# Layer 0 in four groups of two graphs instead of three of 2, 4 and 2; bias of the graph layer as a product with one row; expert biases in one fp32r pass; banks two for z and three for y

## The chip, the cores and the metric

One Trainium2 chip, all 8 cores, each with 8 of the 64 graphs and all the weights; nothing passes between the cores. Each core has TensorE (PE), VectorE (DVE), ScalarE (ACT), GpSimd (POOL) and SyncE (SP, which here only issues transfers). The metric is device microseconds of the slowest core.

## The reference, cut to what matters

There are 64 graphs of 128 nodes with 128 features. Two layers follow each other, each with a graph part and a feed-forward part with 8 experts:

```python
def _L0_gnn_ref(x, adj, eps, W1, b1, W2, b2):
    aggregated = jnp.einsum('bnm,bmd->bnd', adj, x)
    h = (1.0 + eps) * x + aggregated
    h = jax.nn.relu(h @ W1 + b1)                    # 128 -> 256
    return h @ W2 + b2                              # 256 -> 128
def _L0_ffn_ref(x, Wg, bg, W1, b1, W2, b2):
    _, idx = jax.lax.top_k(x @ Wg + bg, K)          # 2 of 8 experts, weight 1 each
    mask = jax.nn.one_hot(idx, E, dtype=x.dtype).sum(axis=-2)
    ...
    h = jax.nn.gelu(jnp.einsum('td,edh->teh', xf, W1) + b1[None], approximate=False)   # H = 256
    y = jnp.einsum('teh,ehd->ted', h, W2) + b2[None]
    out = jnp.einsum('ted,te->td', y, mf)
...
x = x + _L0_gnn_ref(_layernorm(x, axis=-1), adj, ...)
x = x + _L0_ffn_ref(_layernorm(x, axis=-1), ...)
x = x + _L1_gnn_ref(_layernorm(x, axis=-1), adj, ...)   # 5 small node groups out of nodes 0..24, two graph convolutions
x = x + _L1_ffn_ref(_layernorm(x, axis=-1), ...)        # 8 experts of 128 -> 128 -> 128, top 2 by softmax
```

## The kernel before

Everything of a core stays on chip between the first loads and the last stores. The order of each engine is written out by hand: the main loop runs over `STEPS`, one step for each group of graphs and expert, and the tables `PE_PLACES`, `ACT_PLACES`, `DVE_PLACES` (name of a piece of work, its group, step, part of the step) say what else stands in between; step -1 is what stands ahead of the loop. `POOL_PLACES` is GpSimd's order. Each engine works off its list in order; semaphores join them.

A step of layer 0 (kind 0) is one expert for one group, with two halves of the hidden layer. A half step on PE is `z_mm` (three passes of 32-bit reduced precision, fp32r: high part of the weights by high part of x, high by low, low by high) and `y_mm` of the step two before (`LAG = 2`; fp32 products of 128 columns, each in two passes in the trace). ACT applies gelu to a z bank and writes `hid`; DVE multiplies y with the expert's weight of each token and adds it to the running sum (`acc`), one 128x128 instruction per graph. Layer 0 has `SIZES = (2, 4, 2)`, so steps 0 to 7, 8 to 15 and 16 to 23. Layer 1 has steps 24 to 39 (kind 1: the tokens 25 to 127 of four graphs packed on three blocks, 384 columns) and 40 to 47 (kind 2: the tokens 0 to 24, which alone take part in layer 1's graph layer, 256 columns).

Banks of PSUM: three for z (`Z_RING`), two for y (`Y_RING`), and pa, pb, pc for all else. z of a chunk waits for the gelu `Z_RING` chunks back, y of a step for the accumulation `Y_RING` steps back:

```python
if q >= Z_RING:
    pe.wait_ge(s["gelu_done"], q - Z_RING + 1)
...
if i >= Y_RING:
    pe.wait_ge(s["acc_done"], 2 * (i - Y_RING + 1))
```

Ahead of the experts of a group of layer 0 come its graph layer and its choice of experts: `stats0` (layer norm statistics on DVE, the power -0.5 on GpSimd), `norm0`, `eye` (adj plus 1 + eps on the diagonal), `agg0` (aggregation), `hid0` and `hid0_end`, `x1`; then `stats1`, `norm1`, `xt0` (transpose; the high part is ACT's copy, the low part, `xt_lo`, DVE's remainder), `score0` (PE's scores, then DVE's `pick`: the two best of eight), `rows0` (the weights transposed) and `b2mix0` (bias: weights by a block-diagonal table `b2_diag`), `b2add0`. `split` n cuts a piece of 512 columns of the experts' first weights into a high part on ACT and a low part on DVE. The bias of the graph layer is added to x_in by GpSimd (`x_b2_add`), and `x1` waits for that. `warm` are idle products that keep PE going; `block_turn` and `block_tok` (the selection products) prepare layer 1's adjacency.

Of the kernel before, what the change touches and what calls it, by code (L numbers as in the profile page):

```python
# [20 lines left out]
SIZES = (2, 4, 2)  # L21
GROUPS = len(SIZES)
FROM = [sum(SIZES[:n]) for n in range(GROUPS)]

# [1048 lines left out]
```

## Time and profile before

| | |
|---|---|
| median of 3 runs | 132.5 us (131.78 to 132.7) |
| the profiled execution | 132.35 us |
| its span, slowest core (core 7) | 130.0 us, others 128.2 to 129.4 |
| granted clock, mean | 1.000 on cores 0, 2, 3, 4; 0.987 on core 7, 0.982 on core 6 |
| busy of core 7: PE, DVE, ACT, POOL | 119.5, 89.4, 53.2, 19.8 us |

The span is from the first to the last instruction of a core; 2.35 us of the execution's time lie around it. Busy time of PE overlaps its own next instruction, as matmuls are pipelined; for what a matmul costs, the distance to the next one's start is the better reading. All rows are of core 7, where nothing else is said.

### The profile page before, as it was taken

To read this page: it belongs to the slowest core of one execution; us is meant where nothing else is said; L and a number is where in the kernel's file an instruction comes from. 1 tells how busy PE (TensorE), PEld (TensorE's weight loads), DVE (VectorE), ACT (ScalarE), POOL (GpSimd) and SP (SyncE) were. 2 spreads that over 40 slices of the span, in tenths; PEclk is the share of its full clock that TensorE was granted. 3 is DMA by queue.
4 is the path that set the end of the run, shared out by engine and by line. 5 is a ranking of instruction groups with operands and counts; after the bars stand their busy time and mean duration, and the time that the engine had idled before them with its cause. 6 is when DMAs were issued, how large, how long until landed. Compare 5 with 4: busy or idle time off the path is not lost.

```text
span 130.0 us, 2492 instructions; the slowest of 8 cores (128.2 to 130.0 us)
## 1 busy us (share of the span) xinstructions
PE 119.5 (92%) x853; PEld 105.5 (81%) x853; DVE 89.4 (69%) x364; ACT 53.2 (41%) x106; POOL 19.8 (15%) x29
## 2 busy tenths in 40 slices
PE   6493899999999999999999999999999999997991
PEld 4282549997996899999999799977899799886880
DVE  0627766999656553835366999879998448899772
ACT  4033243774743654444435346441532054334240
POOL 2306700500002200000003230402420000222000
PEclk9999779999999999999999999999999999999999
DMA  5899999600000000000000000000000001000101
GB/s 116 131 285 301 306 324 329 222 21 0 0 5 0 3 8 16 5 0 0 0 0 8 4 20 8 0 0 8 5 3 0 0 19 47 0 0 0 61 5 40
DMA packets 4563, 7.47 MB, mean 57 GB/s; under 512 B 530, under 2 KB 2600, under 8 KB 4424
## 3 DMA queue, kind: packets, MB, share of 16 engines
q1 hardware_dynamic: 4408, 7.23, 19.3%
q8 instruction: 7, 0.11, 0.4%
q10 hardware_dynamic: 144, 0.10, 0.3%
q14 instruction: 4, 0.03, 0.1%
HBM read 6.59 MB, written 0.52 MB: 55 GB/s over the span
## 4 chain that ended last, share of the span: by engine, by line
PE 77%; DVE 10%; issue 6%; DMA 2%; POOL 2%; ACT 1%; DVEq 0%; POOLq 0%
PE y L797 31%; PE z L775 8%; PE z L777 8%; PE z L776 8%; DVE out_r L534 3%; PE pc L909 2%; DMA x_in<-in_x 2%; POOL rstd L470 2%; PE pb L820 2%; PE pc L820 2%; PE pc L827 2%; PE y L943 2%; DVE stats L576 1%; PE pa L868 1%; DVE normed L587 1%
## 5 line engine op out<-in xcount | busy, mean ns | idle before, releaser
L797 PE MATMUL y<-stage,hid 128*128 128x128 f32 x384 | 56.0, 277 | 1.4 <-DVE out_r L534 1.2
L389 ACT ACTIVATE hid<-z,tiny 128x256 f32<-128x256 f32 (+2 forms) x72 | 38.6, 544 | 40.3 <-PE z L777 40.3
L797 PEld LDWEIGHTS y<-stage,hid 128*128 128x128 f32 x384 | 50.6, 191 | 5.2 <-issue 3.6
L775 PE MATMUL z<-xt_hi,w_hi 128*128 128x256 f32 (+2 forms) x72 | 28.9, 402 | 0.0
L534 DVE SCALAR_TENSOR_TENSOR x<-y,chosen,x 128x128 f32<-128x128 f32 x58 | 17.7, 345 | 14.6 <-PE y L797 14.4
L777 PE MATMUL z<-xt_hi,w_lo 128*128 128x256 f32 (+2 forms) x72 | 23.0, 320 | 0.0
L776 PE MATMUL z<-xt_lo,w_hi 128*128 128x256 f32 (+2 forms) x72 | 22.9, 318 | 0.0
L470 POOL TENSOR_TENSOR rstd<-var_eps,pow_half 128x2 f32<-128x2 f32 (+3 forms) x11 | 9.1, 824 | 57.1 <-DVE var_eps L581 57.0
L534 DVE SCALAR_TENSOR_TENSOR out_r<-y,share,out_r 128x128 f32<-128x128 f32 x48 | 13.6, 343 | 3.8 <-PE y L797 3.3
L775 PEld LDWEIGHTS z<-xt_hi,w_hi 128*128 128x128 f32 x72 | 13.8, 191 | 1.7 <-issue 0.9
L777 PEld LDWEIGHTS z<-xt_hi,w_lo 128*128 128x128 f32 x72 | 13.6, 188 | 0.7
L776 PEld LDWEIGHTS z<-xt_lo,w_hi 128*128 128x128 f32 x72 | 13.8, 192 | 0.0
L943 PE MATMUL y<-warm 128*128 128x256 bf16 x55 | 8.8, 315 | 1.1 <-DVE warm L745 1.1
L943 PEld LDWEIGHTS y<-warm 128*128 128x128 bf16 x55 | 5.8, 111 | 3.2 <-DVE warm L745 1.1
L534 DVE SCALAR_TENSOR_TENSOR out_c<-y,share,out_c 128x128 f32<-128x128 f32 x16 | 4.9, 346 | 1.3 <-PE y L797 1.0
L576 DVE BATCH_NORM_STATS2 stats<-x_in 128x6 f32<-128x128 f32 x8 | 1.8, 282 | 5.0 <-DMA x_in<-in_x 5.0
L503 POOL TENSOR_TENSOR fw<-pow_base,fw 128x5 f32<-128x5 f32 x1 | 1.2, 1166 | 25.7 <-DVE fw L720 25.7
L380 ACT ACTIVATE w_hi<-stage 128x512 fp32r<-128x512 f32 x6 | 3.8, 626 | 2.5 <-DMA stage<-in_e_w 2.5
L713 DVE TENSOR_TENSOR w_lo<-stage,w_hi 128x512 fp32r<-128x512 f32 x6 | 4.0, 685 | 0.0
L489 POOL TENSOR_TENSOR power<-pow_base,exponent 128x3 f32<-128x3 f32 (+1 forms) x3 | 2.4, 805 | 8.7 <-DVE exponent L637 8.7
L587 DVE TENSOR_SCALAR normed<-x_in,mean_var,rstd 128x128 f32<-128x128 f32 x8 | 2.7, 390 | 1.4 <-POOL rstd L470 1.4
L810 PE MATMUL pc<-adj,normed 128*128 128x128 f32 x8 | 1.2, 288 | 2.6 <-DVE normed L587 2.6
(170 smaller groups left out, 139.2 us busy)
## 6 DMA issues: line engine op xcount, KB each, us to landing
stage<-in_e_w SPq DMA_DIRECT2D x12, 256.0 KB, 8.5
late_in<-in_late SPq DMA_DIRECT2D x1, 1408.0 KB, 13.6
out_rest<-out_r SPq DMA_DIRECT2D x2, 192.0 KB, 1.9
gnn<-in_gnn SPq DMA_DIRECT2D x1, 320.0 KB, 6.0
x_in<-in_x SPq DMA_DIRECT2D x2, 128.0 KB, 5.4
adj<-in_adj SPq DMA_DIRECT2D x2, 128.0 KB, 5.1
x_in<-in_x SPq DMA_DIRECT2D x1, 256.0 KB, 6.6
adj<-in_adj SPq DMA_DIRECT2D x1, 256.0 KB, 7.1
```

What stands on the lines that cost most here:

```text
L380: return nc.scalar.activation(dst, src, ACT.Copy)
L389: nc.scalar.activation(hid[:, q % HID_RING, 0:w], z[q % Z_RING][:, 0:w], ACT.Gelu, bias=bias)\
L470: nc.gpsimd.tensor_tensor(rstd[k][:, at], var_eps[k][:, at], pow_half[:, 0:at.stop - at.start], ALU.pow)\
L534: return V.scalar_tensor_tensor(out=to, in0=y[i % Y_RING][rows, j * P:(j + 1) * P], scalar=weights_of[kind][rows, b, e:e + 1], in1=src[row ...
L587: last = V.tensor_scalar(normed[k][:, b, :], src[:, b, :], mean_var[k][:, b, 0:1], rstd[k][:, b:b + 1], ALU.subtract, ALU.mult)
L713: V.tensor_tensor(w_lo[:, at], stage[:, i, :], w_hi[:, at].bitcast(F32), ALU.subtract)\
L775: mm(dst, w_hi[:, cols], xt_hi[kind][:, span], start=True, stop=False)
L776: mm(dst, w_hi[:, cols], xt_lo[kind][:, span], start=False, stop=False)
L777: mm(dst, w_lo[:, cols], xt_hi[kind][:, span], start=False, stop=True).then_inc(s["z_ready"], 1)
L797: last = mm(y[i % Y_RING][:, j * P:(j + 1) * P], hid[:, q % HID_RING, j * P:(j + 1) * P], stage[:, piece, at:at + P], start=(c == 0), stop ...
L820: mm(hid0_bank(n, c)[:, 0:g], g0_w1[:, c * P:(c + 1) * P], agg0_t[:, 0:g], start=True, stop=True)\
L943: mm(y[1][:, 0:2 * P], warm[:, 0:P], warm[:, :], start=True, stop=True)
```

## The change

Layer 0 has four groups of two graphs, so 32 steps; layer 1's steps are now 32 to 47 and 48 to 55. The loads of x and adj are cut the same way, and the graph layer's weights come as two transfers of 128 KB and one row, instead of one of 320 KB with the bias repeated over 128 partitions. GpSimd no longer adds the bias to x_in: a product of a row of ones with the bias row starts the accumulation of x1 in PSUM. `agg0_t` and `hid0_t` have two buffers. The experts' weights of each token are written two times (layer 0, where they are 0 or 1) or three times (layer 1) side by side in `weights`, zeroed at the start; one transpose gives 64 or 96 rows, and one fp32r pass over them multiplies high and low parts of weights and bias table, stacked along the rows: `b2_part` holds the high part, its low part in the second 32 rows is DVE's (`b2_rest`), `rows_rest` is the low part of layer 1's weights. z has two banks, y three. All four tables are new (below).

```diff
-SIZES = (2, 4, 2)
-GROUPS = len(SIZES)
-FROM = [sum(SIZES[:n]) for n in range(GROUPS)]
+SIZE = 2
+GROUPS = B // SIZE
+GROUP_COLS = SIZE * P
...
-Z_RING = 3
+Z_RING = 2
 HID_RING = 8
-Y_RING = 2
+Y_RING = 3
...
-WARM = (14, 10, 4, 5, 4, 6, 6, 6)
+WARM = (14, 10, 4) + (2,) * 9
...
+TERMS = (2, 3)
+STACK = PACK * E
...
-    ("warm", 0, -1, 0), ("agg0", 0, -1, 0), ("warm", 1, -1, 0), ("hid0", 0, -1, 0), ("hid0_end", 0, -1, 0),
...
+    ("warm", 0, -1, 0), ("warm", 1, -1, 0), ("agg0", 0, -1, 0), ("warm", 2, -1, 0), ("hid0", 0, -1, 0),
...
-        agg0_t = sb("agg0_t", [P, T])
-        hid0_t = sb("hid0_t", [P, HALVES, T])
+        agg0_t = sb("agg0_t", [P, 2, GROUP_COLS])
+        hid0_t = sb("hid0_t", [P, 2, HALVES, GROUP_COLS])
...
+        weights = [sb(f"weights{k}", [P, len(BLOCKS[k]), TERMS[min(k, 1)], PACK, E]) for k in range(3)]
+        rows_t = [sb(f"rows_t{k}", [TERMS[min(k, 1)] * STACK, len(BLOCKS[k]), P], F32R) for k in range(3)]
...
-        bank = ((pa, pc, pb), (pa, pa), (pb,))
...
+        bank = ((pa, pc, pb, pa), (pc, pc), (pb,))
...
             load_group(0)
-            sp.dma_start(gnn0[:, :], a["gnn0"]).then_inc(s["gnn0_loaded"], 16)
+            sp.dma_start(g0_w1[:, :], a["g0_w1"]).then_inc(s["w1_loaded"], 16)
             load_group(1)
+            sp.dma_start(g0_w2[:, :, :], a["g0_w2"]).then_inc(s["w2_loaded"], 16)
+            load_group(2)
             load_piece(0)
             load_piece(W1_PIECES)
             load_piece(1)
-            load_group(2)
+            load_group(3)
...
+            def b2_high(_):
+                act.wait_ge(s["b2_loaded"], 16)
+                copy(b2_part[:, :, :], b2_diag[:, :, :]).then_inc(s["b2_hi"], 1)
...
-            def x_b2_add(n):
-                pool.wait_ge(ln[0]["normed"], n + 1)
-                if n == 0:
-                    pool.wait_ge(s["gnn0_loaded"], 16)
-                nc.gpsimd.tensor_tensor(x_in[:, gs(n), :], x_in[:, gs(n), :], wide(g0_b2[:, :], 1, SIZES[n]), ALU.add)\
-                    .then_inc(s["x_b2_done"], 1)
...
+            nc.gpsimd.memset(ones[:, :], 1.0).then_inc(s["ones_set"], 1)
...
+            for k in range(3):
+                nc.gpsimd.memset(weights[k][:, :, :, :, :], 0.0).then_inc(s["weights_zero"], 1)
...
             def x1_add(n):
                 dve.wait_ge(s["x1_ps"], n + 1)
-                dve.wait_ge(s["x_b2_done"], n + 1)
...
+            def rows_rest(k, n):
+                low = slice((TERMS[1] - 1) * STACK, TERMS[1] * STACK)
+                dve.wait_ge(ex[k]["rows_t"], n + 1)
+                V.tensor_tensor(rows_t[k][low, n, :], bank[k][n][low, 0:P], rows_t[k][low, n, :].bitcast(F32), ALU.subtract)\
+                    .then_inc(ex[k]["rows_lo"], 1)
+
+            def b2_rest(_):
+                dve.wait_ge(s["b2_hi"], 1)
+                low = slice(STACK, 2 * STACK)
+                V.tensor_tensor(b2_part[low, :, :], b2_diag[low, :, :], b2_part[low, :, :].bitcast(F32), ALU.subtract)\
+                    .then_inc(s["b2_split"], 1)
...
             def x1_mm(n):
+                if n == 0:
+                    pe.wait_ge(s["ones_set"], 1)
+                    pe.wait_ge(s["b2_row_loaded"], 16)
+                pe.wait_ge(s["hid0_done"], n * HALVES + (HALVES if n else 1))
+                mm(bank[0][n][:, 0:GROUP_COLS].rearrange("p (b d) -> p b d", b=SIZE), ones[:, :], wide(g0_b2[:, :], 1, SIZE),
+                   start=True, stop=False)
                 pe.wait_ge(s["hid0_done"], n * HALVES + HALVES)
...
-                pe.wait_ge(ex[k]["rows_t"], n + 1)
+                pe.wait_ge(ex[k]["rows_lo" if k else "rows_t"], n + 1)
                 if k == 0 and n == 0:
-                    pe.wait_ge(s["b2_loaded"], 16)
-                mm(bank[k][n][:, 0:width(k, n)], rows_t[0:count, at, :],
-                   b2_diag[0:count, 1 if k else 0, 0:width(k, n)], start=True, stop=True).then_inc(ex[k]["b2_ps"], 1)
+                    pe.wait_ge(s["b2_split"], 1)
+                layer = 1 if k else 0
+                mm(bank[k][n][:, 0:width(k, n)], rows_t[k][:, n, :], b2_part[0:TERMS[layer] * STACK, layer, 0:width(k, n)], start=True, stop=True).then_inc(ex[k]["b2_ps"], 1)
```

PE, the start of the program up to the first z, before (agg_t and hid_t are `agg0_t` and `hid0_t`, gnn the graph layer's weights, tiny holds the identity):

```order
L943 MATMUL y<-warm 128x256 x9
L827 MATMUL pa<-gnn,hid_t 128x128 x4
L810 MATMUL pc<-adj,normed 128x128 x4
L943 MATMUL y<-warm 128x256 x4
L820 MATMUL pc<-agg_t,gnn 128x512
L820 MATMUL pb<-agg_t,gnn 128x512
L943 MATMUL y<-warm 128x256 x6
L840 MATMUL pa<-tiny,normed 128x128 x2
L827 MATMUL pc<-gnn,hid_t 128x128 x8
L775 MATMUL z<-xt_hi,w_hi 128x256
```

The same place after:

```order
L868 MATMUL pa<-g_w,hid_t 128x128 x4
L842 MATMUL pc<-adj,normed 128x128 x2
L984 MATMUL y<-warm 128x256 x8
L849 MATMUL pc<-agg_t,g_w 128x256 x2
L984 MATMUL y<-warm 128x256 x8
L881 MATMUL pa<-tiny,normed 128x128 x2
L984 MATMUL y<-warm 128x256 x2
L861 MATMUL pc<-g_b,ones 128x256
L868 MATMUL pc<-g_w,hid_t 128x128 x4
L807 MATMUL z<-xt_hi,w_hi 128x256
```

The four graphs of group 1 had their aggregation, a hidden layer of 512 columns and x1 ahead of the first z; now there are two graphs there, with the one-row product ahead of x1, and the next groups follow within the loop.

DVE, from group 0's x1 to the remainder `xt_lo` that the first z waits for, before:

```order
L608 TENSOR_TENSOR x<-pa,x_in 128x256
L576 BN_STATS stats<-x_in 128x6 x2
L579 BN_AGGR mean_var<-stats 128x2 x2
L581 TENSOR_SCALAR var_eps<-mean_var 128x2
L576 BN_STATS stats<-x 128x6 x2
L579 BN_AGGR mean_var<-stats 128x2 x2
L581 TENSOR_SCALAR var_eps<-mean_var 128x2
L587 TENSOR_SCALAR normed<-x,mean_var,rstd 128x128 x2
L713 TENSOR_TENSOR w_lo<-stage,w_hi 128x512
L587 TENSOR_SCALAR normed<-x_in,mean_var,rstd 128x128 x2
L597 SCALAR_TENSOR_TENSOR adj<-tiny,eps_col,adj 128x256
L615 TENSOR_TENSOR xt_lo<-pa,xt_hi 128x256
```

The same place after:

```order
L625 TENSOR_TENSOR x<-pa,x_in 128x256
L620 TENSOR_TENSOR gate_part<-tiny,gate_part 128x2x8
L594 BN_STATS stats<-x 128x6 x2
L597 BN_AGGR mean_var<-stats 128x2 x2
L599 TENSOR_SCALAR var_eps<-mean_var 128x2
L745 TENSOR_TENSOR w_lo<-stage,w_hi 128x512
L605 TENSOR_SCALAR normed<-x,mean_var,rstd 128x128 x2
L594 BN_STATS stats<-x_in 128x6 x2
L597 BN_AGGR mean_var<-stats 128x2 x2
L599 TENSOR_SCALAR var_eps<-mean_var 128x2
L615 SCALAR_TENSOR_TENSOR adj<-tiny,eps_col,adj 128x256
L632 TENSOR_TENSOR xt_lo<-pa,xt_hi 128x256
```

The statistics of x1 (x) come ahead of those of the next group now, and the `w_lo` split moved up; the next group's statistics and adj still stand ahead of `xt_lo`.

DVE, in the loop around the new remainder `b2_rest`, after:

```order
L666 TENSOR_TENSOR weights<-order,sorted_order 128x2x16
L605 TENSOR_SCALAR normed<-x,mean_var,rstd 128x128 x2
L695 TENSOR_TENSOR b_part<-b_diag,b_part 32x1024
L594 BN_STATS stats<-x_in 128x6 x2
L597 BN_AGGR mean_var<-stats 128x2 x2
L599 TENSOR_SCALAR var_eps<-mean_var 128x2
L576 TENSOR_TENSOR x<-pa,x 128x256
L745 TENSOR_TENSOR w_lo<-stage,w_hi 128x512
L552 SCALAR_TENSOR_TENSOR x<-y,weights,x 128x128
L615 SCALAR_TENSOR_TENSOR adj<-tiny,eps_col,adj 128x256
L552 SCALAR_TENSOR_TENSOR x<-y,weights,x 128x128 x2
L605 TENSOR_SCALAR normed<-x_in,mean_var,rstd 128x128 x2
```

Before, these places held, behind the first choice of experts:

```order
L648 TENSOR_TENSOR chosen<-order,sorted_order 128x16
L587 TENSOR_SCALAR normed<-x,mean_var,rstd 128x128 x4
L713 TENSOR_TENSOR w_lo<-stage,w_hi 128x512 x2
L534 SCALAR_TENSOR_TENSOR x<-y,chosen,x 128x128
L615 TENSOR_TENSOR xt_lo<-pc,xt_hi 128x512
L534 SCALAR_TENSOR_TENSOR x<-y,chosen,x 128x128 x2
L673 TENSOR_TENSOR block<-block,tiny 128x512
L677 TENSOR_REDUCE degree<-block 128x4
L678 TENSOR_SCALAR no_degree<-degree 128x4
L679 TENSOR_TENSOR safe_degree<-degree,no_degree 128x4
L534 SCALAR_TENSOR_TENSOR x<-y,chosen,x 128x128
```

The low part of the bias table and the statistics of group 3 stand ahead of the bias addition (x<-pa,x) and of the split that the z of step 4 needs; the first accumulation (x<-y,weights,x) comes behind them.

## Rows read from the trace of the kernel before

**Rows 1.** First page: the span; busy us of each engine, share of the span, instructions.
```profile
span 130.0 us, 2492 instructions; the slowest of 8 cores (128.2 to 130.0 us)
...
PE 119.5 (92%) x853; PEld 105.5 (81%) x853; DVE 89.4 (69%) x364; ACT 53.2 (41%) x106; POOL 19.8 (15%) x29
```

**Rows 2.** PE's instructions in order of time: start us, us, engine, line, operation.
```profile
21.25 0.36 PE L775 MATMUL z<-xt_hi,w_hi 128*128 128x256 f32 x1
...
85.39 0.42 PE L775 MATMUL z<-xt_hi,w_hi 128*128 128x384 f32 x1
...
116.21 0.36 PE L775 MATMUL z<-xt_hi,w_hi 128*128 128x256 f32 x1
```

**Rows 3.** The chain of waits: start us, us, what.
```profile
10.34 1.46 POOL rstd L470
```

**Rows 4.** Windows: stretch and its length, busy us of each engine, granted clock.
```profile
11.00:12.00 1.00, 0.00 (x0) 0.00 (x0) 0.18 (x1) 0.20 (x1) 1.00 (x2) 1.00 1.06 296
...
15.00:16.00 1.00, 0.94 (x2) 0.50 (x2) 0.50 (x4) 0.17 (x1) 0.83 (x2) 0.50 1.00 296
...
22.00:24.00 2.00, 2.00 (x20) 1.90 (x20) 1.86 (x12) 1.62 (x4) 0.18 (x1) 1.00 0.92 273
...
88.00:90.00 2.00, 1.80 (x12) 1.48 (x11) 1.90 (x9) 0.58 (x1) 0.85 (x1) 1.00 0.05 13
118.00:120.00 2.00, 1.16 (x10) 0.79 (x8) 1.83 (x11) 0.92 (x3) 0.00 (x0) 1.00 0.00 0
```

**Rows 5.** Spans of the cores.
```profile
core 3: 128.5 us, clock 1.000
```

**Rows 6.** The chain of waits within stages B and C.
```profile
22.55 0.69 PE y L943 x6
...
31.15 0.43 PE pb L820 x2
31.58 0.62 PE pa L868 x2
...
34.37 0.44 PE y L797 x4
35.17 0.44 PE y L797 x4
...
48.24 0.23 PE z L775
...
48.94 0.89 PE y L797 x8
...
101.32 0.84 PE pa L868 x2
```

**Rows 7.** DVE's instructions in order of time; in brackets idle time before and releaser.
```profile
8.76 0.87 DVE L576 BATCH_NORM_STATS2 stats<-x_in 128x6 f32<-128x128 f32 x4 [2.70 <-DMA x_in<-in_x]
...
13.25 0.41 DVE L608 TENSOR_TENSOR x<-pa,x_in 128x256 f32<-128x256 f32 x1
...
31.55 0.18 DVE L624 TENSOR_TENSOR score_b<-pc,tiny 128x32 f32<-128x32 f32 x1
...
33.59 0.19 DVE L648 TENSOR_TENSOR chosen<-order,sorted_order 128x32 f32<-128x32 f32 x1
```

**Rows 8.** PE's weight loads in order of time (PEld).
```profile
31.51 0.29 PEld L868 LDWEIGHTS pa<-b_diag,rows_t 16*128 16x128 f32 x2 [0.33 <-issue]
...
95.72 0.73 PEld L890 LDWEIGHTS pb<-norm_tok,normed 100*128 100x128 f32 x4
```

**Rows 9.** Groups by line and form: count, busy us, mean ns, idle before.
```profile
L389 ACT ACTIVATE hid<-z,tiny 128x256 f32<-128x256 f32 x40 | 18.6, 473 | 18.9 <-PE z L777 18.9
...
L713 DVE TENSOR_TENSOR w_lo<-stage,w_hi 128x512 fp32r<-128x512 f32 x6 | 4.0, 685 | 0.0
```

**Rows 10.** First page, transfers: count, KB each, us from issue to landing.
```profile
x_in<-in_x SPq DMA_DIRECT2D x2, 128.0 KB, 5.4
...
x_in<-in_x SPq DMA_DIRECT2D x1, 256.0 KB, 6.6
```

More of the change, by code:

```diff
@@ L143, in gs @@
 def gs(n):
-    return slice(FROM[n], FROM[n] + SIZES[n])
+    return slice(n * SIZE, (n + 1) * SIZE)
 def ms(m):
@@ L187, in program @@
         tiny = sb("tiny", [P, sum(size(shape) for shape in TINY.values())])
-        gnn0 = sb("gnn0", [P, sum(size(shape) for shape in GNN0.values())])
+        g0_w1 = sb("g0_w1", [P, HALVES * P])
+        g0_w2 = sb("g0_w2", [P, HALVES, P])
+        g0_b2 = sb("g0_b2", [1, P])
+        ones = sb("ones", [1, P])
         middle = sb("middle", [P, sum(size(shape) for shape in MIDDLE.values())])
         late_in = sb("late_in", [P, sum(size(shape) for shape in LATE.values())])
-        v = {**views(tiny, TINY), **views(gnn0, GNN0), **views(middle, MIDDLE), **views(late_in, LATE)}
-        ident, g0_w1, g0_w2, g0_b1, g0_b2 = (v[n] for n in ("ident", "g0_w1", "g0_w2", "g0_b1", "g0_b2"))
+        v = {**views(tiny, TINY), **views(middle, MIDDLE), **views(late_in, LATE)}
+        ident, g0_b1 = (v[n] for n in ("ident", "g0_b1"))
         gate_w, gate_b, rank, eps_in = (v[n] for n in ("gate_w", "gate_b", "rank", "eps"))
@@ L354, in _ @@
                 sp.wait_ge(s["acc_done"], 2 * L0_END[n])
-                for b in range(FROM[n], FROM[n] + SIZES[n]):
+                for b in range(n * SIZE, (n + 1) * SIZE):
                     h, at = b // PACK, b % PACK * CORE
@@ L358, in _ @@
                     sp.dma_start(x2c[at:at + CORE, h, :], core).then_inc(x2c_loaded[h], 16)
-                for b in range(FROM[n], FROM[n] + SIZES[n]):
+                for b in range(n * SIZE, (n + 1) * SIZE):
                     if b % PACK:
@@ L393, in agg0, with hid0 @@
                 act.wait_ge(s["agg0_ps"], n + 1)
-                if n:
-                    act.wait_ge(s["hid0_ps"], n * HALVES)
-                copy(agg0_t[:, 0:SIZES[n] * P], bank[0][n][:, 0:SIZES[n] * P]).then_inc(s["agg0_done"], 1)
+                if n >= 2:
+                    act.wait_ge(s["hid0_ps"], (n - 1) * HALVES)
+                copy(agg0_t[:, n % 2, :], bank[0][n][:, 0:GROUP_COLS]).then_inc(s["agg0_done"], 1)
             def hid0_half(n, c):
-                g = SIZES[n] * P
-                if n:
-                    act.wait_ge(s["x1_ps"], n)
-                act.wait_ge(s["hid0_ps"], n * HALVES + c + 1)
-                nc.scalar.activation(hid0_t[:, c, 0:g], hid0_bank(n, c)[:, 0:g], ACT.Relu, bias=g0_b1[:, c:c + 1])\
+                if n >= 2:
+                    act.wait_ge(s["x1_ps"], n - 1)
+                act.wait_ge(s["hid0_ps"], n * HALVES + (HALVES if n else c + 1))
+                nc.scalar.activation(hid0_t[:, n % 2, c, :], hid0_ps(n, c), ACT.Relu, bias=g0_b1[:, c:c + 1])\
                     .then_inc(s["hid0_done"], 1)
+            def hid0(n):
+                for c in range(HALVES if n else 1):
+                    hid0_half(n, c)
             def xt(k, n):
@@ L534, in add @@
                         return V.scalar_tensor_tensor(out=to, in0=y[i % Y_RING][rows, j * P:(j + 1) * P],
-                                                      scalar=weights_of[kind][rows, b, e:e + 1], in1=src[rows, b, :],
+                                                      scalar=weights[kind][rows, n, 0, j, e:e + 1], in1=src[rows, b, :],
                                                       op0=ALU.mult, op1=ALU.add)
@@ L921, in conv_mm @@
                 for q in range(PAIRS):
-                    last = mm(pc[:, q * P:(q + 1) * P], norm_t[:, q, :], supp[:, q, :], start=True, stop=True)
+                    last = mm(pa[:, q * P:(q + 1) * P], norm_t[:, q, :], supp[:, q, :], start=True, stop=True)
                 last.then_inc(s["conv_ps"], 1)
@@ L1020, in layout @@
         "g0_b1": v["L0_gnn_b1"].reshape(2, P).T,
-        "g0_b2": rows("L0_gnn_b2"),
+        "g0_b2": v["L0_gnn_b2"].reshape(1, P),
         "gate_w": np.stack([v["L0_ffn_Wg"], v["L1_ffn_router_w"].T], axis=1),
@@ L1061 @@
         found = {**layout({**values, "x": values["x"][mine], "adj": values["adj"][mine]}), **constants()}
-        for together, fields in (("tiny", TINY), ("gnn0", GNN0), ("middle", MIDDLE), ("late", LATE)):
+        for together, fields in (("tiny", TINY), ("middle", MIDDLE), ("late", LATE)):
             found[together] = np.concatenate([found.pop(name).reshape(P, size(shape))
```

151 lines of the change are left out of this document (75 added, 76 removed), and 62 rows, old and new, of tables (ACT_PLACES, DVE_PLACES, PE_PLACES, POOL_PLACES).

## The prediction

> **What bounds the kernel now.** I read the first page of the profile first. TensorE (PE) is busy in 92% of the span, VectorE (DVE) in 69%, ScalarE (ACT) in 41% [rows 1]. PE is the bound on the average, so I looked at where it is not. I cut the span at three places in PE's list of instructions [rows 2]: the first product with expert weights (z) at 21.25 us, the z at 85.39 by which the feed-forward part of layer 0 has ended, and the first z of the last kind of step at 116.21. Stage A is 21.25 us, B 64.14, C 30.82, and D 13.79 to the span's end at 130.0.
>
> *A is a chain of latencies.* Group 1 has four graphs. The chain of waits goes through its x, its statistics, a power on GpSimd (1.46 us for four columns), four normalisations, the aggregation, its hidden layer and its x1, and only then z [rows 3]. Core 7 pays more than the others: PE stands still from 10.8 to 13.4, and the granted clock then reads 0.50, the lower level of 1.2 GHz [rows 4]. Core 3, at a clock of 1.000, has a span of 128.5 [rows 5]. So the low clock costs some 1.5 us, on the core that sets the time.
>
> *B is PE's own work.* A half step with two graphs (three z passes of 0.12, then two y products) comes every 0.80 us, of which y is 0.44; with four graphs z is 3 x 0.235 and y 0.89, together 1.595 [rows 6]. 32 x 0.80 + 16 x 1.595 = 51.1. With the steps put in between (scores, transposes, biases, group 2's graph layer, two rounds of idle products, the first of layer 1) I count 63, against 64.1 measured. Hardly anything waits.
>
> *C and D have holes.* C holds the graph layer of layer 1, a chain over PE, ACT and DVE, and DVE is busy 1.90 of 2 us where PE gets 1.80. In D, DVE works off the last choice of experts, and PE gets 1.16 of 2 us [rows 4]: y has two banks and waits until DVE has emptied one.
>
> **The change, stage by stage.** The sum is made against the profiled execution: 132.35 us at a span of 130.0, so 2.35 lie around the span; the median shown, 132.5, is within 0.15 of it.
>
> *A.* Group 1 now has two graphs; groups 2 and 3 come behind the first z. The x of group 1 landed at 8.7 (DVE waited for it until 8.76 [rows 7]) with 832 KB of the queue up to its end; now it is 512 KB. The queue then moved about 250 KB a us, so I put it at 7.5. Statistics for two graphs take half of four's, 1.0 with gaps; the power half of 1.46, 0.7; two normalisations 0.6, adj 0.5, aggregation 0.45, done at 10.75. The addition x1 of group 0, at 13.25 before [rows 7], waited for GpSimd's bias pass and for group 1's normalisations; without the pass it starts at 10.3. Its statistics, power and normalisation (1.0, 0.8, 0.6 with a split beside) end at 13.2, the transpose and ACT's copy at 13.9; but DVE has group 2's statistics and adj (0.9 + 0.5) ahead of the remainder, so xt_lo ends at 14.9. PE meanwhile does the hidden layer (0.86 from 11.3), idle products, and x1 of group 1 with its bias (1.5 from 13.6). First z at **15.2**, -6.05. The low clock came behind the 2.6 us hole; ahead of z I find no hole over 1 us now. If it stays, 1.5 comes back.
>
> *B.* Narrower z: 16 half steps of 1.595 become 32 of 0.80: +0.1, rounded to 0.2. One more group's graph layer inside: aggregation 0.45, hidden layer 2 x 0.43 [rows 6], x1 0.89: +2.2. Two rounds of six idle products leave the loop: 2 x 0.69 [rows 6], -1.4. The selection products move to C: -0.86. Two more small transposes: +0.2.
> The experts' biases in fp32 have a tax of their own: over 16 rows one took 0.62 where a 128-row product of the same 256 columns took 0.43 [rows 6]; PE's weight load came after 0.33 of idle there, while one with 100 rows had none [rows 8]. Two of 256 columns and one of 512 are 0.62 + 0.62 + 1.05 = 2.3. They become four single passes over 64 rows: 0.12 each bare, 0.3 with the tax. I take 0.3, as 64 rows are still part of the array: 1.2, so -1.1.
> The graph bias is now a product with one row: bounds 0.43 and 0.62; I take 0.62, nearest to the 16 rows; two in the loop, +1.2. (The Trainium skill, TensorE: Matmul & The Clock Gate, section Why this matters for your kernels, says that a single product of 32 rows takes the time of one of 128. The trace has 0.62 against 0.43; by the page's rule the sum would be 1.1 lower.) PE's own work in B: +0.45.
>
> DVE is the question in B. With three y banks y of step i-2, in PE's step i, waits for the accumulation of step i-5. By y in step 9, DVE must have done, from xt_lo on: three layer-norm statistics (2.7), three splits (2.1 at 0.685 [rows 9]), three pairs of normalisations (1.8), two x1 (0.8), adj (0.5), two choices of experts (2 x 2.2, the 31.55 to 33.78 of a choice before [rows 7]), the new remainder of 32x1024 (1.3, twice a split), bias (0.4), xt_lo (0.4), layer 1's block (1.75 and 1.0), fuse (0.4) and ten accumulations at 0.30 (3.0): 20.5 us, ready at 35.4 to 35.8. PE's own work to that place is 20.2, at 35.4. They are level; before, DVE was busy 1.86 of 2 us in that region without holding PE up [rows 4]. Bounds for the stalls of B: 0.4 (this place alone) and 5 (all that DVE gains there shows: 1.3, one more choice 2.2, layer-norm overheads 1.5). I take 2.0, since later DVE has half its time free. B: 64.14 + 0.45 + 2.0 = **66.6**.
>
> ACT gets 96x1024 more, about 1.1, and idles 18.9 us before 40 activations [rows 9]: hidden; without that cover 1.1. GpSimd gets memsets of 1056 columns ahead of its first power at 4.4, done by 2.5, and loses three bias passes: nothing. SP's queue gets four more issues of 0.4; the pieces land well ahead of their steps, the last bias table (now 384 KB) by 17, its step at 21.
>
> *C.* Two bias products of 0.84 [rows 6] become passes of 0.18, with 96 rows like 100 untaxed: -1.3. Selection +0.86. Remainders of 32 rows on DVE, where it is full: +0.4, bounds 0 and 0.7. The third y bank lets PE run on over DVE's bursts: PE's own work in C counts 28.4 of 30.8, so 0 to 2.4 is to be had; I take 1.2, as the other half is the graph layer's chain. C: 30.8 - 0.85 - 0.45, **29.5**.
>
> *D.* Bias 0.62 to 0.2, -0.4; with three banks most of the 1.1 of holes near 119 goes, -1.0 (bounds 0 and 1.1). D: **12.4**.
>
> 15.2 + 66.6 + 29.5 + 12.4 = 123.7, 6.3 less than 130.0: **126.0 us**.
>
> **Rivals.**
> *DVE becomes the bound in B.* All 5 us stall y, 3 more than taken: **129.0**. For: the level count at step 9. Against: from the middle of B DVE has slack, and y may run two steps ahead.
>
> *Transfers bound the front.* 128 KB took 5.4 us from issue, 256 KB 6.6 [rows 10]. If the smaller ones land no earlier than the large, x of group 1 comes at 8.7 as before and z starts at 16.5: **127.3**. (The Trainium skill, DMA: Bandwidth & Descriptors, section Measured, says to batch transfers to 1 MiB, small ones being far from peak; this change cuts 256 and 320 KB to 128. The rows have the same direction, not the size.)
>
> *Slower: two z banks.* A half step's z may start only when ACT has finished the one two back. Two half steps are 1.61; z 0.36, activation 0.47 [rows 9] and hand-overs of about 0.2 leave 0.6, and a side copy of ACT (0.4 to 0.6) eats that. If each of B's 64 half steps waited 0.10, the gain of 6.3 would be gone; at 0.14 it is 126.0 + 9.0 = **135.0**. Against: ACT waits 0.47 per activation for PE, and side copies stand beside a third of them.
>
> *No stall.* The 2.0 of B does not come, and the third bank gives 1 more in C: **123.0**.
>
> *The single pass saves nothing:* B's 1.1, C's 1.3 and D's 0.4 come back, 128.8.
>
> **How the numbers follow.** Forecast 126.0, own range 124 to 128: 0.58. DVE bound 0.14, transfers 0.08, no stall 0.11, pass saves nothing 0.03, two z banks 0.04, and 0.02 for what I don't see. From 122.5 to 130 holds all but the last two and the tails of the others, about 0.85. Within 1% (1.3 us, about what a measurement of this kernel can tell from no change) is 131.0 to 133.7, which DVE bound and late transfers reach together: 0.06; slower 0.05; faster 0.89.
>
> **What would show it.** First z at 14.5 to 16.5, no 0.50 clock on the slowest core; half steps at 0.80; the experts' bias passes at 0.3 or less, the one-row product at 0.62; PE idle in front of y with DVE named, 2 us in all between 25 and 50; B 66 to 67, C 29 to 30, D 12 to 13. I am wrong if z waits for ACT in the loop, if z starts after 18, or if C stays at 31 because the graph chain alone sets it.

## The result and the profile after

The changed kernel took 124.25 us (median of 4 runs, 124.12 to 124.35), the kernel before 132.6 (4 runs, 131.78 to 133.19): ratio 0.937, 95% interval 0.932 to 0.943. The forecast was 126.0 with a range of 122.5 to 130.0. All rows below are of one execution of 124.12 us, and of core 6 where no other is named. 1.8 us of its time lie around its span, where the kernel before had 2.35.

The first page, and under it the three cuts that answer to [rows 2], from PE's instructions in order of time:

```profile
span 122.3 us, 2667 instructions; the slowest of 8 cores (121.8 to 122.3 us)
...
PE 116.8 (96%) x900; PEld 109.0 (89%) x900; DVE 92.8 (76%) x381; ACT 58.6 (48%) x128; POOL 19.1 (16%) x32
```

```profile
16.42 0.37 PE L807 MATMUL z<-xt_hi,w_hi 128*128 128x256 f32 x1
...
81.39 0.42 PE L807 MATMUL z<-xt_hi,w_hi 128*128 128x384 f32 x1
...
110.04 0.36 PE L807 MATMUL z<-xt_hi,w_hi 128*128 128x256 f32 x1
```

| stage | before | forecast | after |
|---|---|---|---|
| A, to the first z | 21.25 | 15.2 | 16.42 |
| B, layer 0 | 64.14 | 66.6 | 64.97 |
| C | 30.82 | 29.5 | 28.65 |
| D, to the span's end | 13.79 | 12.4 | 12.26 |
| around the span | 2.35 | 2.35 | 1.8 |

The core that ends last is the one whose first z starts last, as behind its first z every core takes nearly the same time: 108.7 to 108.9 us on the eight cores before, 105.9 to 106.0 after. So the changed kernel gained 4.8 of its 7.7 us of span ahead of the first z of the slowest core (21.25 before, where the other cores had 19.45 to 20.65; 16.42 after, others 15.83 to 16.29), and 2.8 behind it.

PE's busy time fell by only 2.7 us, the span by 7.7: what went is mostly time in which PE stood still (a hole, in what follows). PE's whole list of waits is now this (what it waited for, us in total, times, longest):

```profile
PE y L984 <- DVE warm L777: 1.1, 1, 1.1
PE y L829 <- DVE out_r L552: 0.5, 1, 0.5
PE pa L881 <- DVE normed L605: 0.3, 1, 0.3
PE pa L842 <- DVE normed L605: 0.3, 1, 0.3
PE pa L861 <- ACT hid_t L417: 0.2, 1, 0.2
```

The windows that answer to [rows 4] (stretch, its length, busy us of PE, PEld, DVE, ACT, POOL, granted clock, DMA share, GB/s). From 88 to 90 PE has 2.00 of 2 where it had 1.80; the last window lies in D, where the choice of experts made the largest holes before (1.16 of 2):

```profile
88.00:90.00 2.00, 2.00 (x14) 1.77 (x13) 1.86 (x8) 1.04 (x2) 0.00 (x0) 1.00 0.01 4
...
112.00:114.00 2.00, 1.59 (x14) 1.35 (x13) 1.83 (x11) 0.55 (x3) 0.00 (x0) 1.00 0.00 0
```

PE on the way to the first z (start us, us, engine, line, operation, idle before and releaser):

```profile
6.64 0.71 PE L842 MATMUL pa<-adj,normed 128*128 128x128 f32 x4 [0.28 <-DVE normed L605]
...
9.18 0.67 PE L861 MATMUL pa<-g_b,ones 1*128 1x256 f32 x2 [0.23 <-ACT hid_t L417]
9.78 1.16 PE L868 MATMUL pa<-g_w,hid_t 128*128 128x128 f32 x8
...
14.30 0.44 PE L881 MATMUL pa<-tiny,normed 128*128 128x128 f32 x2 [0.30 <-DVE normed L605]
14.57 0.38 PE L984 MATMUL y<-warm 128*128 128x256 bf16 x2
14.88 0.69 PE L861 MATMUL pc<-g_b,ones 1*128 1x256 f32 x2
15.51 1.16 PE L868 MATMUL pc<-g_w,hid_t 128*128 128x128 f32 x8
```

And DVE, the places that answer to [rows 7] and the place in step 9 that the forecast named:

```profile
10.98 0.42 DVE L625 TENSOR_TENSOR x<-pa,x_in 128x256 f32<-128x256 f32 x1 [0.98 <-PE pa L868]
...
15.42 0.42 DVE L632 TENSOR_TENSOR xt_lo<-pa,xt_hi 128x256 fp32r<-128x256 f32 x1
...
21.13 1.22 DVE L695 TENSOR_TENSOR b_part<-b_diag,b_part 32x1024 fp32r<-32x1024 f32 x1
...
35.35 0.34 DVE L552 SCALAR_TENSOR_TENSOR x<-y,weights,x 128x128 f32<-128x128 f32 x1
```

The first wait in PE's list stands ahead of the first idle product. In the loop no z waits for ACT and no y for DVE until 114.06. The first z waits for PE itself: xt_lo is there at 15.84, but x1 of group 1, with its one-row product, runs to 16.42. The small products (rows of 1, 64 and 96) beside [rows 6] and [rows 8]:

```profile
22.88 0.38 PE L908 MATMUL pa<-b_part,rows_t 64*128 64x256 f32 x1
23.19 0.71 PE L829 MATMUL y<-stage,hid 128*128 128x128 f32 x4
...
84.86 0.45 PE L908 MATMUL pc<-b_part,rows_t 96*128 96x384 f32 x1
85.14 0.34 PE L807 MATMUL z<-xt_hi,w_hi 128*128 128x384 f32 x1
```

### The profile page after: what moved, and what is told of

It is laid out like the page before. It is cut to its first block, busy times and chain, and to the rows that moved or that the text cites. A ratio compares the mean times of both kernels' runs of the same rounds, so it can differ in the third digit from the quotient of the medians.

```text
span 122.3 us, 2667 instructions; the slowest of 8 cores (121.8 to 122.3 us)
## 1 busy us (share of the span) xinstructions
PE 116.8 (96%) x900; PEld 109.0 (89%) x900; DVE 92.8 (76%) x381; ACT 58.6 (48%) x128; POOL 19.1 (16%) x32
## 4 chain that ended last, share of the span: by engine, by line
PE 84%; DVE 7%; DMA 3%; POOL 2%; issue 2%; ACT 0%; DVEq 0%; POOLq 0%
PE y L829 34%; PE z L807 9%; PE z L809 9%; PE z L808 9%; DMA x_in<-in_x 3%; PE pa L950 2%; PE pa L868 2%; POOL rstd L492 2%; PE pa L849 1%; DVE out_r L552 1%; PE pa L861 1%; PE pb L941 1%; DVE normed L605 1%; PE pa L941 1%; PE pa L842 1%
## 5 line engine op out<-in xcount | busy, mean ns | idle before, releaser
L404 ACT ACTIVATE hid<-z,tiny 128x256 f32<-128x256 f32 (+1 forms) x88 | 42.9, 492 | 38.6 <-PE z L809 38.3
L807 PE MATMUL z<-xt_hi,w_hi 128*128 128x256 f32 (+1 forms) x88 | 32.9, 374 | 0.0
L809 PE MATMUL z<-xt_hi,w_lo 128*128 128x256 f32 (+1 forms) x88 | 25.8, 293 | 0.0
L808 PE MATMUL z<-xt_lo,w_hi 128*128 128x256 f32 (+1 forms) x88 | 25.7, 292 | 0.0
L492 POOL TENSOR_TENSOR rstd<-var_eps,pow_half 128x2 f32<-128x2 f32 (+2 forms) x13 | 10.0, 766 | 60.5 <-DVE var_eps L599 60.5
L552 DVE SCALAR_TENSOR_TENSOR x<-y,weights,x 128x128 f32<-128x128 f32 x58 | 17.5, 345 | 2.4 <-PE y L829 2.2
L808 PEld LDWEIGHTS z<-xt_lo,w_hi 128*128 128x128 f32 x88 | 16.9, 192 | 0.0
L552 DVE SCALAR_TENSOR_TENSOR out_r<-y,weights,out_r 128x128 f32<-128x128 f32 x48 | 13.8, 344 | 0.3
L552 DVE SCALAR_TENSOR_TENSOR out_c<-y,weights,out_c 128x128 f32<-128x128 f32 x16 | 4.4, 344 | 0.2 <-PE y L829 0.2
L597 DVE BATCH_NORM_AGGREGATE mean_var<-stats 128x2 f32<-128x6 f32 x26 | 3.2, 166 | 0.5
```

Source lines behind the costliest of these rows:

```text
L404: nc.scalar.activation(hid[:, q % HID_RING, 0:w], z[q % Z_RING][:, 0:w], ACT.Gelu, bias=bias)\
L492: nc.gpsimd.tensor_tensor(rstd[k][:, at], var_eps[k][:, at], pow_half[:, 0:at.stop - at.start], ALU.pow)\
L552: return V.scalar_tensor_tensor(out=to, in0=y[i % Y_RING][rows, j * P:(j + 1) * P], scalar=weights[kind][rows, n, 0, j, e:e + 1], in1=src[ ...
L597: V.bn_aggr(mean_var[k][:, b, :], stats[k][:, b, :]).then_inc(ln[k]["moments"], 1)
L807: mm(dst, w_hi[:, cols], xt_hi[kind][:, span], start=True, stop=False)
L808: mm(dst, w_hi[:, cols], xt_lo[kind][:, span], start=False, stop=False)
```

## The experiments

The times are medians of four sessions, each with the kernel before beside it. It took 131.6 in the first (banks back, fp32 biases, GpSimd's bias, three remainders) and in the second (banks alone, second hole, one remainder, early row), 132.7 in the third (hole back, both holes, piece first), 132.5 in the last (fewer idle products). The changed kernel itself stood in none of them; it took 124.25 where the kernel before took 132.6. A difference to it is therefore one between sessions. The time behind the first z (span less the z's start) doesn't depend on how the front of a core went, so each difference is also given by it:

| kernel | behind the first z, its eight cores, us |
|---|---|
| before; with both holes filled | 108.7 to 108.9; 108.7 to 109.0 |
| before, two and three banks | 107.9 to 108.0 |
| changed; with the hole back | 105.9 to 106.0; 105.9 to 106.0 |
| changed, fp32 biases | 108.6 to 108.7 |
| changed, GpSimd's bias for groups 1 to 3 | 104.7 to 104.8 |
| changed, one more remainder | 106.6 to 106.7 |
| changed, old banks | 125.5 to 127.2, one core 133.3 |

**Two y banks again.** The theory to test was that the new orders need the third bank.

```diff
-Z_RING = 2
+Z_RING = 3
-Y_RING = 3
+Y_RING = 2
```

> The changed kernel with the banks as before: three for z, two for y, all else as changed. By the prediction's terms the third y bank gave 1.2 us in C (bounds 0 and 2.4) and 1.0 in D, and in B nothing was lost by the second z bank: so this kernel should take 124.25 + 2.2 = about 126.4 us, with PE's idle time in front of y back, DVE named. Rival: the new orders alone keep y from waiting, and the banks hardly matter: 124.0 to 124.6. Rival of the slower kind: two z banks cost something in each half step, then this kernel is faster in B than the changed one.

Measured: 151.64 us, ratio to before 1.149 (1.142 to 1.156). All three forecasts missed; the loss is 27.4 us where 2.2 was the most. Seven cores have spans of 141.3 to 143.2 at 0.987 or more, core 0 has 149.6 at 0.932. On core 1 (141.3) PE's waits in front of y are:

```profile
PE y L829 <- DVE x L552: 9.2, 9, 1.7
PE y L829 <- DVE out_r L552: 5.3, 5, 1.9
PE y L829 <- ACT hid L404: 1.8, 3, 0.7
```

16.3 us of the 19 by which this core is longer than in the changed kernel are there, 14.5 of them with DVE named. It isn't that DVE is too slow, as its own rows on that core show:

```profile
55.88 0.42 DVE L576 TENSOR_TENSOR x<-pb,x 128x256 f32<-128x256 f32 x1 [3.75 <-PE pb L908]
56.34 0.61 DVE L552 SCALAR_TENSOR_TENSOR x<-y,weights,x 128x128 f32<-128x128 f32 x2
```

DVE stands still for 3.75 us: next in its list is a bias addition, whose product PE issues at 55.47 (L908), and the accumulations that would empty the y banks are queued behind it. PE then stands 1.25 in front of y at 57.10 for these accumulations. So the two lists have places that fit only when PE may be three y banks ahead; with two, each engine waits for what stands further down in the other's list. On core 0 the granted clock is also at 0.50 from 110 to 120, behind a stretch where PE was busy 3.43 of 5 us; that core has 6 to 8 us more than the others, so of the 27 some 19 are waits and the rest goes with the low clock.

**Two and three banks in the kernel before,** with the old orders (`Z_RING = 2`, `Y_RING = 3`, nothing else).

> The kernel before with z in two banks and y in three, all orders as they were. Theory from the first runs: the third y bank pays where PE waits for DVE to empty one, and in the old orders that is only C and D. In the trace of before PE waits in front of y for some 2 us in these stages; the bank gives back 0.5 to 2 of them, so 130 to 131 us beside some 131.8. Rival 1: no change (within 0.4 us), the holes are the graph chain's. Rival 2: two z banks cost in the old orders, since steps of four graphs have a gelu of 512 columns (0.7 us and more) for each z of 0.7: slower, 134 or more.

Measured: 131.44, ratio 0.996 (0.992 to 1.001). The 1.2 us for which PE waited in front of y are gone from its list, 0.4 in front of z for ACT has come, and the spans are 127.4 to 129.0 where they were 128.2 to 130.0. By the times the bank alone is worth 0.5, which the interval doesn't separate from nothing. The traces separate it: behind the first z every core is 0.6 to 1.0 faster. Stage by stage on core 1, B is 64.15 as before, C 31.18 (0.36 more) and D 12.62 (1.17 less). So in the old orders the bank gives 1.2 in D and nothing in C, where the forecast had put 1.2 as well.

**Expert biases in fp32 again.**

```diff
-  rows_t[k][:, n, :], b2_part[0:TERMS[layer] * STACK, layer, 0:width(k, n)]
+  rows_t[k][:, n, :], b2_diag[0:STACK, layer, 0:width(k, n)]
```

(and without `b2`, `rows1`, `rows2` on ACT and DVE, which make high and low parts)

> The changed kernel with the experts' biases again as fp32 products, over 32 rows, without the high and low parts on ACT and DVE. PE's price by the rows: 256 columns 0.62 against 0.31, five times, 384 columns 0.84 against 0.28 or 0.35, twice: 1.6 + 1.0 = +2.6 us, if all of it lies on PE's path: 126.9. Rival: the remainders on DVE (1.22 and three of 0.36) and ACT's copies cost as much as the pass saves, since they stand on the chain: then within 0.5 of 124.25.

Measured: 126.92, ratio 0.962 (0.958 to 0.967), 2.7 more than the changed kernel, and 2.7 more behind the first z, as expected. This is net of the remainders that DVE no longer makes. Over 32 rows an fp32 bias of 256 columns goes from 22.96 to the next product at 23.58, 0.62.

**GpSimd's bias again for groups 1 to 3,** the one-row product for group 0 alone.

```diff
+            def x_b2_add(n):
+                pool.wait_ge(ln[0]["normed"], n + 1)
+                nc.gpsimd.tensor_tensor(x_in[:, gs(n), :], x_in[:, gs(n), :], wide(g0_b2w[:, :], 1, SIZE), ALU.add)\
+                    .then_inc(s["x_b2_done"], 1)
...
             def x1_mm(n):
                 if n == 0:
-                mm(bank[0][n][:, 0:GROUP_COLS].rearrange("p (b d) -> p b d", b=SIZE), ones[:, :], wide(g0_b2[:, :], 1, SIZE),
-                   start=True, stop=False)
+                    mm(bank[0][n][:, 0:GROUP_COLS].rearrange("p (b d) -> p b d", b=SIZE), ones[:, :],
+                       wide(g0_b2[:, :], 1, SIZE), start=True, stop=False)
```

> The changed kernel, but the graph bias of groups 1 to 3 is added to x_in by GpSimd again (0.72 each), only group 0 keeps the product with one row. The product took 0.63 on PE. Theory: all three are on PE's path, so -1.9 us, 122.4, unless x of group 1 is then bound by xt_lo: the first z came at 16.42 and xt_lo ended at 15.84, so one of the three is worth 0.58 at most. Rival: GpSimd's pass slows DVE beside it (one normalisation took 0.74 instead of 0.34 beside a power before) and holds back the power of the next norm, so the gain is under 1 us: 123.5 or more.

Measured: 122.46, ratio 0.929 (0.925 to 0.932); spans 120.2 to 120.7. The three products cost PE 3 x 0.62 = 1.86, and 1.8 came back: 0.5 ahead of the slowest core's first z, some 1.15 behind it for the two in the loop, the rest within the spread of the spans. GpSimd does the same additions beside them.

**One and three more remainders on DVE,** ahead of `b2_rest`, which the first bias pass waits for.

```diff
+                for j in range(3):
+                    V.tensor_tensor(b2_idle[low, j, :, :], b2_diag[low, :, :], b2_part[low, :, :].bitcast(F32), ALU.subtract)
```

> The changed kernel with three idle copies of the new remainder of the bias table ahead of it on DVE: 3 x 1.22 = 3.7 us more DVE work in the first steps of the loop; the result is unchanged. The prediction held DVE level with PE by step 9. In the changed kernel the accumulation that y of step 9 waits for ended at 35.65 and y went at 37.32, so 1.7 us were free. If that place sets it: +2.0 us, 126.2. If DVE were the bound in B: +3.7, 127.9. If PE has slack because other places are looser: under +1. But the bias product of step 3 and the split for step 4 stand behind the copies too and had less than 0.7 free: by those +3.0 at once, of which the later steps give nothing back: 127.3.

> The changed kernel with one more remainder of 32x1024 (1.2 us of DVE) ahead of the one that the first bias pass waits for. With three of them (3.5 us) PE stood 2.96 us in front of that pass, so its slack there is some 0.5; one alone gives a wait of 0.7, and with no hole near 3 us the granted clock stays at 1.000: 124.5 to 125.2. Rival: the orders are so tight that each us on DVE costs a full one or more also without the low clock: 125.5 to 126.

Measured: one more 124.86 (+0.6), as expected; three more 130.07 (+5.8), more than any of its four forecasts. With one, PE waits 0.68 in front of the pass, so the changed kernel has 0.5 of room there. With three it waits 2.96, and what follows is half as fast (PE and then two windows of core 0):

```profile
25.45 0.35 PE L911 MATMUL pa<-b_part,rows_t 64*128 64x256 f32 x1 [2.96 <-DVE b_part L698]
25.73 1.03 PE L832 MATMUL y<-stage,hid 128*128 128x128 f32 x4
26.69 1.22 PE L864 MATMUL pb<-g_b,ones 1*128 1x256 f32 x2
```

```profile
25.00:30.00 5.00, 4.55 (x17) 3.58 (x18) 4.56 (x16) 0.00 (x0) 0.69 (x1) 0.60 0.15 56
30.00:35.00 5.00, 5.00 (x34) 5.00 (x34) 2.52 (x12) 2.50 (x6) 0.00 (x0) 0.72 0.00 0
```

The one-row product takes 1.15 to its successor instead of 0.62, and full speed is back near 32.8. Of the 5.8 us, 3.0 are the wait. That the other 2.8 are the low clock behind it can be read on core 0: from the bias pass to the aggregation of the next group (L842, here L845) PE takes 7.65 (25.45 to 33.10), in the changed kernel 4.53 (22.40 to 26.93), 3.1 more.

**The hole ahead of the first aggregation.** The change also moves ten idle products (`warm` 1) from behind group 0's aggregation to ahead of it, which the forecast doesn't mention. In the kernel before, core 7 and under it core 0 (the first line is the same on both):

```profile
1.06 3.17 PE L943 MATMUL y<-warm 128*128 128x256 bf16 x14 [1.06 <-DVE warm L745]
6.12 0.71 PE L810 MATMUL pa<-adj,normed 128*128 128x128 f32 x4 [1.90 <-DVE normed L587]
6.67 1.26 PE L943 MATMUL y<-warm 128*128 128x256 bf16 x10
...
6.06 1.22 PE L810 MATMUL pa<-adj,normed 128*128 128x128 f32 x4 [1.83 <-DVE normed L587]
7.07 2.34 PE L943 MATMUL y<-warm 128*128 128x256 bf16 x10
```

The 14 idle products ahead of the hole take 0.21 each on every core, twice the 0.11 of core 7's ten behind it: PE starts at the lower level. On six cores it is still there behind the hole. On core 6 the aggregation takes 0.71, but the ten products behind it 2.03. Only core 7 runs at full speed up to its second hole. In the changed kernel 24 idle products fill the place, and the aggregation takes 0.71 to 0.74 on all eight cores. Here the ten are back behind it:

```diff
-    ("warm", 0, -1, 0), ("warm", 1, -1, 0), ("agg0", 0, -1, 0), ("warm", 2, -1, 0), ("hid0", 0, -1, 0),
+    ("warm", 0, -1, 0), ("agg0", 0, -1, 0), ("warm", 1, -1, 0), ("warm", 2, -1, 0), ("hid0", 0, -1, 0),
```

> The changed kernel with the ten idle products behind group 0's aggregation, as before, and not ahead of it. Theory: in the kernel before PE stood still for 1.8 to 2.6 us ahead of that aggregation, and on six cores the four products then took 1.22 instead of 0.71, with the hidden layer 1.3 to 2 us later than on core 7; the changed order fills that hole, and this is a part of what stage A gained. With the hole back the low clock comes back on most cores, the first z starts at 17 to 18 and the time is 125.2 to 126 beside 124.3. Rival: the chain behind group 0 has room, and it costs no more than 0.3.

Measured: 127.52, ratio 0.961 (0.956 to 0.967): 3.3 more than the changed kernel, twice the upper end of what was expected. All of it lies ahead of the first z; behind it nothing changed. Core 0 and core 5 of that run, one after the other:

```profile
5.90 0.71 PE L842 MATMUL pa<-adj,normed 128*128 128x128 f32 x4 [1.68 <-DVE normed L605]
6.45 1.69 PE L984 MATMUL y<-warm 128*128 128x256 bf16 x14
...
6.66 1.23 PE L842 MATMUL pa<-adj,normed 128*128 128x128 f32 x4 [2.44 <-DVE normed L605]
7.68 3.19 PE L984 MATMUL y<-warm 128*128 128x256 bf16 x14
```

Behind 1.68 us of standing still core 0 was at full speed, began z at 16.47 and has a span of 122.4; core 5, behind 2.44, was still at half speed, the 14 idle products took 3.19 instead of 1.69, z began at 19.79 and the span is 125.8. At the lower level the idle products themselves are in the way. The length of the hole alone doesn't tell which it will be: on core 4 the aggregation took 1.22 behind 1.80, on core 3 0.71 behind 2.01.

**Both holes filled in the kernel before,** and the second one alone (22 idle products ahead of group 1's aggregation).

```diff
-WARM = (14, 10, 4, 5, 4, 6, 6, 6)
+WARM = (14, 10, 4, 5, 4, 6, 6, 6, 22)
...
-    ("warm", 0, -1, 0), ("agg0", 0, -1, 0), ("warm", 1, -1, 0), ("hid0", 0, -1, 0), ("hid0_end", 0, -1, 0),
-    ("warm", 2, -1, 0), ("warm", 3, -1, 0), ("x1", 0, -1, 0), ("agg0", 1, -1, 0), ("warm", 4, -1, 0),
+    ("warm", 0, -1, 0), ("warm", 1, -1, 0), ("agg0", 0, -1, 0), ("warm", 2, -1, 0), ("hid0", 0, -1, 0), ("hid0_end", 0, -1, 0),
+    ("warm", 2, -1, 0), ("warm", 3, -1, 0), ("x1", 0, -1, 0), ("warm", 8, -1, 0), ("agg0", 1, -1, 0), ("warm", 4, -1, 0),
```

> The kernel before with 22 idle bf16 products (some 2.5 us) where PE stands still ahead of group 1's aggregation. Theory: the granted clock of 0.50 behind that hole goes from core 7, and the span of the slowest core falls by up to 1.5 us, to 128.5; 130.5 us beside 131.8. Rival: the idle products end late and push the aggregation back by a few tenths, and the clock was the affair of one core in one execution: no change (131.5 to 132).

> The kernel before with the ten idle products ahead of group 0's aggregation and 22 more ahead of group 1's, so that both holes are filled. Theory: no low clock at the front on any core; the aggregation of group 1 stands at 13.1 to 13.9, where its normalisation ends, and the first z follows 6.4 behind, at 19.5 to 20.2 on every core; the slowest span is 128.5 and the time 130.2 to 130.9 beside 131.6. Then the low clock was about 1 of the 8 us that the change gained. Rival: filling only the second hole made it 2 us slower, as idle products in front of real ones end late; here too, 132.5 or more.

Measured: the second hole alone 133.84, ratio 1.016 (1.007 to 1.025); both 131.99, ratio 0.996 (0.993 to 1.000). With both, the first z stands at 19.6 to 20.3 on every core, as expected, where it was 19.45 to 21.25; the spans are 128.5 to 129.1. With the second alone it stands at 20.4 to 22.5: on seven of the cores the hole was shorter or not there, since behind the first one their group 0 had run late, and the 22 products stood in the way of real work. So in the kernel before, the low clock is worth 0.5 us by the ratio (at most 1.0), which the interval doesn't separate from nothing; in the changed kernel the same ten products carry 3.3.

**Three versions on top of GpSimd's bias.** First, the one-row product into an idle y bank ahead of the aggregation; then also the first piece of expert weights ahead of group 2's x in the queue; then also five idle products fewer.

```diff
+        x1_ps = (y[2], pc, pb, pa)
...
-    ("warm", 0, -1, 0), ("warm", 1, -1, 0), ("agg0", 0, -1, 0), ("warm", 2, -1, 0), ("hid0", 0, -1, 0),
+    ("warm", 0, -1, 0), ("warm", 1, -1, 0), ("x1_row", 0, -1, 0), ("agg0", 0, -1, 0),
+    ("warm", 2, -1, 0), ("hid0", 0, -1, 0),
...
-            load_group(2)
             load_piece(0)
+            load_group(2)
...
-WARM = (14, 10, 4) + (2,) * 9
+WARM = (14, 5, 4) + (2,) * 9
```

> The kernel with GpSimd's bias for groups 1 to 3, and group 0's one-row product put into an idle y bank ahead of the aggregation, where PE waits anyway; the four products of x1 begin with the half of the hidden layer that is done first. Theory: that product lay on the chain from x to the first z with 0.6; x1 of group 0 on DVE comes at 10.3 instead of 11.0, the first z at 15.3 instead of 15.95, and all of it reaches the end: 121.8 us beside 122.4. Rival: the remainder xt_lo waits for the power on GpSimd, now queued behind the bias pass of group 1, or for DVE's statistics of group 2; the first z stays at 15.7 to 15.9 and the time at 122.3.

> The last version, with the first piece of the experts' weights ahead of the x and adj of group 2 in the queue of transfers. Theory: on the cores that came last there, ScalarE and VectorE stood still for the first piece (2.0 us on core 2) ahead of the normalisation that the first z waits for; a micro-second earlier it holds nobody, the first z comes at 14.6 to 15.4 on every core and the time is 121.3. Rival: x of group 2 is then late for its statistics, which also stand ahead of xt_lo, and nothing is won: 122.3.

> The last version with five idle products instead of ten between the arrival of group 0's x and the one-row product. Theory: in the last version the idle products and the one-row product ended late on the slowest core (the aggregation at 7.17, its input ready since 6.01 there); five fewer bring the aggregation to 6.1 to 6.6, the slowest core's first z from 15.81 to 15.3, and the time to 121.9 beside 122.4. Rival: the hole that they leave lets the granted clock fall as in the run with the hole back, and the time is 123.5 or more.

Measured: 122.33 (ratio 0.930, 0.923 to 0.936), 122.37 (0.922, 0.916 to 0.928) and 123.12 (0.929, 0.923 to 0.935). The expected 121.8, 121.3 and 121.9 came in none of them. The first was right in its mechanism on some cores: z begins at 14.60 on core 4, whose span is 119.4. On others another wait took the place. On cores 3, 5 and 7 the idle products ended late and the aggregation stood at 7.1 to 7.2. On core 2 DVE stood before the split of the first piece, with the normalisation that the first z needs queued behind it:

```profile
13.48 0.69 DVE L758 TENSOR_TENSOR w_lo<-stage,w_hi 128x512 fp32r<-128x512 f32 x1 [2.01 <-ACT w_hi L399]
14.09 0.60 DVE L616 TENSOR_SCALAR normed<-x,mean_var,rstd 128x128 f32<-128x128 f32 x2
```

The second version removed that (z at 14.9 to 15.8), but core 0 again lost 1.1 to idle products that ended late, the aggregation standing at 7.17 with its input there at 6.01. The third took five of them out, and then some cores were at the lower level again: on core 3 the aggregation took 1.22 without any hole ahead of it, on core 2, behind a hole of 1.39, the first products of the hidden layer took 1.22 instead of 0.70, and z began at 16.4 and 16.7. None of the three beats the 122.46 of the plain version by more than the measurement tells; it is the simplest of them, and its cores differ least.

## Why the prediction was right, and where it wasn't

**Where the time goes.** Right: holes and PE's own work, with DVE's load as the risk. The total of the execution shown came 1.9 below the forecast, from terms that missed in both directions: A +1.2, B -1.6, C -0.85, D -0.1, around the span -0.55. That it came no further off is in part luck, as A's miss took back most of B's.

**A, mis-sized by 1.2.** The step that failed is "without the pass it starts at 10.3". x1 of group 0 on DVE started at 10.98 and waited for PE: the one-row product is on this chain with 0.60 (9.18 to 9.78), and x landed 0.5 later on core 6 (3.84) than on core 7 before. The term had counted the one-row product for group 1 only. Its second miss is the last event: xt_lo (15.84 against 14.9) was not last, PE's x1 of group 1 was, by 0.6. The version with GpSimd's bias takes 0.5 off that end: z on its slowest core at 15.95.

**A, a cause that wasn't seen.** "The low clock came behind the 2.6 us hole" is true of core 7 alone. The rows for group 0 [rows 7] and the chain [rows 3] were read on the one core at full speed behind its first hole; on six others the first aggregation took 1.22 instead of 0.71, core 3 among them, which the forecast takes as the core without a low clock because its column reads 1.000 [rows 5]. The forecast of A came as near as it did because the change fills that hole: PE stands 0.28 there on core 6, at most 0.77 on the others. Put back, it costs 3.3 us. The forecast had 1.5 for the clock, on core 7. It found "no hole over 1 us" ahead of z, which is so, but without the ten idle products that see to it; that part is luck. (The Trainium skill, TensorE: Matmul & The Clock Gate, part 1, says that the same kernel shows a different number of slow matmuls from run to run. Cores of one run do so here: 0.71 and 1.22 behind holes of 1.90 and 1.83.)

**B, own work.** Half steps come every 0.80 (z at 32.76, 33.56 and 34.37). With no wait in B, its 64.97 are PE's own work, 0.4 more than the 64.6 counted. The single pass over 64 rows took 0.31 (22.88 to 23.19) against 0.3, the one-row product 0.63 against 0.62. The experiments give both sums: 2.7 for the single passes (1.1 + 1.3 + 0.4 = 2.8 in the forecast), 1.8 for three one-row products. The pass over 96 rows, which the forecast took as untaxed, took 0.28 instead of 0.18, 0.2 in all over C.
(The rule of the Trainium skill, TensorE: Matmul & The Clock Gate, section Why this matters for your kernels, that 32 rows take the time of 128, weighed in the forecast, does not hold here: 0.62 for 1, 16 and 32 rows in fp32 against 0.43 for 128.)

**B, the stalls.** The step that failed is "I take 2.0": no y of B waits. The count had DVE ready at 35.4 to 35.8 in step 9 and PE at 35.4. DVE was ready at 35.69, with A's delay in it: a choice of experts costs 1.86 (18.58 to 20.44), not 2.2. PE came to y at 37.32, 20.9 behind its first z rather than 20.2. So DVE has 1.6 of room there and 0.5 at the first bias pass. The tight place is the first bias pass, not the y of step 9. That little room is left in this region is what the forecast warned of: three more remainders, 3.7 us on DVE, are paid with 3.0 of waiting and the low clock behind it.

**C and D.** D is as forecast. C gained 0.85 more than said: the third bank had been given half of the 2.4 of holes that it could have had; PE is at 2.00 of 2 where the graph layer's chain was thought to take the other half. Alone, in the old orders, the bank gives nothing in C and 1.2 in D. What it gives in C with the new orders isn't settled, since they don't work without it.

**Rivals.** Two z banks cost nothing that PE's waits show (0.4 in the old orders): no z in the loop waits for ACT, which has 38.3 us of idle time before its gelus. Transfers: 128 KB landed in 5.0, x of group 1 at 7.22, and DVE's 0.63 of waiting for it is not on the way to the first z. DVE did not become the bound, and the single pass saved what it should. "No stall", given a chance of 0.11, had the mechanism of B and C right: no stall, and 0.85 more in C where it said 1. Its total of 123.0 missed as it needed A at 15.2.
